# An attention block and an eight-expert layer on one core: batch 0 in another order, squared scores kept in PSUM

**Profile.** The page is one execution under the profiler, slowest core; times in us unless marked ns, Lnnn a source line. Parts: engine busy times, 40 slices in busy tenths (PEclk is TensorE's granted clock), DMA queues, the critical chain, the costliest instruction groups (busy, mean ns, idle before and its releaser), DMA issues.

```text
span 633.0 us, 9662 instructions
## 1 busy us (share of the span) xinstructions
PE 609.9 (96%) x3004; PEld 509.7 (81%) x3004; DVE 493.1 (78%) x905; ACT 386.2 (61%) x664; POOL 309.2 (49%) x357
## 2 busy tenths in 40 slices
PE   7988999999999999999999999999999999999993
PEld 7766788878888878888878888888878888887882
DVE  6789967799957899967899878887685858576756
ACT  4684445674536674626685525668687786868661
POOL 5577403775403775404875120872736446462422
PEclk9999999999999999999999999999999999999999
DMA  8103001004000104001005107358465664876202
GB/s 266 57 1 101 0 1 35 33 2 134 1 1 34 34 2 133 0 0 66 1 24 175 43 9 166 100 92 225 32 220 43 205 83 166 128 143 166 95 1 99
DMA packets 45251, 49.32 MB, mean 78 GB/s; under 512 B 6433, under 2 KB 40993, under 8 KB 45217
## 3 DMA queue, kind: packets, MB, share of 16 engines
q1 hardware_dynamic: 44512, 47.97, 29.5%
q10 hardware_dynamic: 704, 0.93, 0.6%
HBM read 40.10 MB, written 8.80 MB: 77 GB/s over the span
## 4 chain that ended last, share of the span: by engine, by line
PE 76%; DVE 7%; ACT 7%; issue 3%; DMA 3%; POOL 3%; SPq 0%; ACTq 0%; POOLq 0%; DVEq 0%
PE A L59 15%; PE A L61 15%; PE A L60 15%; PE W L59 10%; PE W L61 10%; PE W L60 10%; DVE kt L1274 1%; DMA out<-xr 1%; DVE kn_lo L1260 1%; ACT l L974 1%; ACT h L1004 1%; PE W L1811 1%; DMA ratio_row<-ratios 1%; PE W L1606 1%; DMA xin<-in_x 1%
## 5 line engine op out<-in xcount | busy, mean ns | idle before, releaser
L830 ACT ACTIVATE kn_hi<-kt 128x512 fp32r<-128x512 f32 x64 | 40.4, 631 | 111.6 <-DVE kt L1274 111.4
L59 PE MATMUL A<-kn_hi,v_lo 128*128 128x512 f32 x256 | 101.2, 395 | 3.8 <-DVE kn_lo L1260 3.6
L61 PE MATMUL A<-kn_hi,v_hi 128*128 128x512 f32 x256 | 99.8, 390 | 0.0
L60 PE MATMUL A<-kn_lo,v_hi 128*128 128x512 f32 x256 | 99.7, 390 | 0.0
L1449 DVE TENSOR_TENSOR h_lo<-h,h_hi 128x512 fp32r<-128x512 f32 x64 | 48.1, 760 | 45.3 <-ACT h L1004 40.4
L1003 ACT ACTIVATE h_hi<-A,b1c 128x512 fp32r<-128x512 f32 x64 | 44.4, 693 | 39.0 <-PE A L61 32.0
L59 PEld LDWEIGHTS A<-kn_hi,v_lo 128*128 128x128 f32 x256 | 48.0, 188 | 19.0 <-DVE kn_lo L1260 7.1
L1260 DVE TENSOR_TENSOR kn_lo<-kt,kn_hi 128x512 fp32r<-128x512 f32 x64 | 51.7, 807 | 14.8 <-ACT kn_hi L830 12.1
L688 POOL TENSOR_TENSOR w_lo<-w_raw,w_hi 128x512 fp32r<-128x512 f32 x32 | 46.4, 1452 | 33.8 <-ACT w_hi L1030 33.8
L1269 DVE SCALAR_TENSOR_TENSOR kt<-W,bias 128x512 f32<-128x512 f32 x64 | 43.8, 684 | 21.9 <-PE W L61 21.9
L61 PEld LDWEIGHTS A<-kn_hi,v_hi 128*128 128x128 f32 x256 | 48.1, 188 | 10.3
(11 more groups left out here) (226 smaller groups left out, 1728.9 us busy)
## 6 DMA issues: line engine op xcount, KB each, us to landing
w_raw<-in_w SPq DMA_DIRECT2D x16, 1024.0 KB, 8.0
xres<-in_x SPq DMA_DIRECT2D x8, 512.0 KB, 3.5
x_dram<-xres SPq DMA_DIRECT2D x8, 512.0 KB
xf<-x_dram SPq DMA_DIRECT2D x16, 256.0 KB, 4.6
xr<-x_dram SPq DMA_DIRECT2D x16, 256.0 KB
out<-xr SPq DMA_DIRECT2D x14, 256.0 KB, 8.4
xin<-in_x SPq DMA_DIRECT2D x3, 1024.0 KB, 5.9
ratio_row<-ratios SPq DMA_DIRECT2D x8, 256.0 KB, 4.9
```

The costliest lines, as they stand in the source:

```text
L59: nc.tensor.matmul(out, w_lo, x_hi, start=start, stop=False)
L60: nc.tensor.matmul(out, w_hi, x_lo, start=False, stop=False)
L61: return nc.tensor.matmul(out, w_hi, x_hi, start=False, stop=stop)
L830: nc.scalar.activation(kn_hi[:, n % KR, :], kt[:, n % 2, :], ACT.Copy).then_inc(kn_hi_ready, 1)
```

**Starting point.**

- median of 3 runs: 636.72 us (635.79 to 637.2)
- profiled execution: its time, its span: 634.79 us, 633.0 us
- TensorE (PE) busy: 609.9 us (96%), 3004 matmuls
- VectorE (DVE) busy: 493.1 us (78%)
- ScalarE (ACT) busy: 386.2 us (61%)
- GpSimd (POOL) busy: 309.2 us (49%)
- granted TensorE clock: 0.998 of full speed

**Task.**

```python
x0 = norm(x)
xn = norm(x0) * ln_w + ln_b
uv = silu(xn @ uv_w.T + uv_b)            # u: 512, v: 512, base: 128 columns
q, k = rope(base * gamma[0] + beta[0]), rope(base * gamma[1] + beta[1])
kernel = square(relu(q @ k.T / sqrt(128) + bias[rel]))
a = (u * (kernel @ v)) @ o_w.T + o_b + x0
x = x + norm(a)
# then an attention projection, eight experts (256 -> 1024 -> 256, gelu),
# a last projection with gelu, and x = x + norm(of it)
```

**Modification.** In batch 0 the lists of ScalarE and VectorE are put in another order: the v tiles no longer wait for the splits of the u and base weights, the third v tile comes behind the base, statistics and low parts are interleaved in another way, and some work of the attention steps moves to later steps. GpSimd makes the low part of the u weights in two halves, behind VectorE's last normalised tiles, takes over `ow_lo`, and does the additions of its `shortcut` behind the first half of the next batch's normalisation. In all batches `squared` writes to the PSUM bank of the scores, and `kn_high` and `kn_low` read it there; so `scores` waits for `kn_ready`, where it waited for `t_ready`.

```diff
@@ GpSimd, batch 0
                 k_low(0, 1)
+                pool.wait_ge(ow_hi_ready, 1)
+                nc.gpsimd.tensor_tensor(ow_lo[:, :, :], ow_raw, ow_hi[:, :, :].bitcast(f32), ALU.subtract
+                                        ).then_inc(ow_split, 1)
                 q_sin(0, 1)
@@ GpSimd, stage2
-                shortcut(b)
+                if not is_first(b):
+                    shortcut(b)
                 if ahead:
                     for h in range(NH):
                         normalise(b + 1, h)
                         normalise_once(b + 1, h)
+                        if is_first(b) and h == 0:
+                            shortcut(b)
@@ GpSimd, ahead of stage 1
             pool.wait_ge(uvw_u_hi, 1)
-            nc.gpsimd.tensor_tensor(uvw_lo[:, :, 0:E], uvw_raw[:, :, 0:E], uvw_hi[:, :, 0:E].bitcast(f32),
-                                    ALU.subtract).then_inc(uvw_u_split, 1)
+            pool.wait_ge(first_hat, 3)
+            for half in range(2):
+                es = slice(half * E // 2, (half + 1) * E // 2)
+                nc.gpsimd.tensor_tensor(uvw_lo[:, :, es], uvw_raw[:, :, es], uvw_hi[:, :, es].bitcast(f32),
+                                        ALU.subtract).then_inc(uvw_u_split, 1)
@@ ScalarE, all batches
-                nc.scalar.activation(kn_hi[:, n % KR, :], kt[:, n % 2, :], ACT.Copy).then_inc(kn_hi_ready, 1)
+                nc.scalar.activation(kn_hi[:, n % KR, :], W[n % 2][:, :], ACT.Copy).then_inc(kn_hi_ready, 1)
@@ ScalarE, first_stage1
-                act.wait_ge(uvw_u_split, 1)
-                act.wait_ge(uvw_b_split, 1)
-                act.wait_ge(uvw_v_split, 2)
                 first_v_tile(0)
                 first_v_tile(1)
-                first_v_tile(2)
                 first_xn(2)
                 first_base_half(0)
+                act.wait_ge(uvw_v_split, 2)
+                act.wait_ge(uvw_b_split, 1)
+                act.wait_ge(uvw_u_split, 2)
                 first_u_tile(0)
                 first_u_tile(1)
+                first_v_tile(2)
+                first_u_tile(2)
                 first_v_tile(3)
+                first_u_tile(3)
                 high(0, 0, q_staged, tq, q_hi, q_hi_ready)
-                first_u_tile(2)
-                first_u_tile(3)
@@ VectorE, all batches
-                nc.vector.tensor_tensor(kn_lo[:, n % KR, :], kt[:, n % 2, :], kn_hi[:, n % KR, :].bitcast(f32),
+                nc.vector.tensor_tensor(kn_lo[:, n % KR, :], W[n % 2][:, :], kn_hi[:, n % KR, :].bitcast(f32),
                                         ALU.subtract).then_inc(kn_ready, 1)
...
-                dve.wait_ge(kn_ready, 16 * b + max(n - 1, 0))
+                dve.wait_ge(kn_staged, 16 * b + max(n - 1, 0))
...
-                nc.vector.scalar_tensor_tensor(kt[:, n % 2, :], kt[:, n % 2, :], 0.0, kt[:, n % 2, :],
+                nc.vector.scalar_tensor_tensor(W[n % 2][:, :], kt[:, n % 2, :], 0.0, kt[:, n % 2, :],
                                                ALU.max, ALU.mult).then_inc(kn_staged, 1)
@@ VectorE, stage2
-                    if n in (1, 2) and is_first(b):
-                        first_v_low(n + 5)
-                    if n == 2 and is_first(b):
+                    if n == 3 and is_first(b):
                         rope_q(0, 1)
-                    if n == 3 and is_first(b):
+                    if n == 4 and is_first(b):
+                        first_v_low(6)
                         rope_q_sum(0, 1)
-                    if n == 4 and is_first(b):
-                        dve.wait_ge(ow_hi_ready, 1)
-                        nc.vector.tensor_tensor(ow_lo[:, :, :], ow_raw, ow_hi[:, :, :].bitcast(f32),
-                                                ALU.subtract).then_inc(ow_split, 1)
+                    if n == 5 and is_first(b):
+                        first_v_low(7)
                         low(0, 1, q_hi_ready, tq, q_hi, q_lo, q_ready)
...
-                    if n == 5:
+                    if n == (6 if is_first(b) else 5):
                         dve.wait_ge(xin_loaded, 16 * (b + 2))
                         stats(b + 1, 0)
-                    if n == 6:
+                    if n == (7 if is_first(b) else 6):
                         stats(b + 1, 1)
@@ TensorE, stage 1 of batch 0
                 first_uv("u1")
+                pe.wait_ge(uvw_u_split, 2)
@@ TensorE, stage1(c) and scores(b, n)
-                    pe.wait_ge(t_ready, 16 * c)
+                    pe.wait_ge(kn_ready, 16 * c)
...
-                    pe.wait_ge(t_ready, 16 * b + n - 1)
+                    pe.wait_ge(kn_ready, 16 * b + n - 1)
```

More of the change, by code:

```diff
@@ L377, in _ @@
             sp.dma_start(b2c[:, :], b2).then_inc(b_loaded, 16)
-            sp.wait_ge(v_ready, TT)
             def half(b, h, ahead):
+                if ahead and is_first(b):
+                    sp.wait_ge(x1_ready, TT * (b + 1))
+                    sp.dma_start(xin[:, :, :], x_v[b + 1]).then_inc(xin_loaded, 16)
+                    sp.wait_ge(v_ready, TT)
                 sp.wait_ge(x2_stored, 32 * b + 16 * h)
                 sp.dma_start(xres[:, :, :], xh_v[b, h]).then_inc(xres_loaded, 16)
-                if ahead:
+                if ahead and not is_first(b):
                     sp.wait_ge(x1_ready, TT * (b + 1))
@@ L927, in stage2 @@
                         high(0, 1, k_staged, tk, k_hi, k_hi_ready)
+                        act.wait_ge(ow_loaded, 16)
+                        nc.scalar.activation(ow_hi[:, :, :], ow_raw, ACT.Copy).then_inc(ow_hi_ready, 1)
                     if n in (1, 2):
@@ L930, in stage2 @@
                             shortcut(b, (n - 1) * TH + t)
-                    if n == 3 and is_first(b):
-                        act.wait_ge(ow_loaded, 16)
-                        nc.scalar.activation(ow_hi[:, :, :], ow_raw, ACT.Copy).then_inc(ow_hi_ready, 1)
-                    if n == 4 and is_first(b):
+                    if n == 5 and is_first(b):
                         high(0, 1, q_staged, tq, q_hi, q_hi_ready)
@@ L1123, in stats, with first_raw_stats @@
                 last.then_inc(stats_ready, 1)
+            def first_raw_stats(a, b):
+                for t in range(a, b):
+                    last = nc.vector.bn_stats(raw6[:, t, :], xin[:, t, :])
+                return last
             def first_stats(c):
                 a, b = chunk_tiles[c]
-                for t in range(a, b):
-                    last = nc.vector.bn_stats(raw6[:, t, :], xin[:, t, :])
-                last.then_inc(first_raw, 1)
+                if c < 2:
+                    first_raw_stats(a, b).then_inc(first_raw, 1)
                 dve.wait_ge(first_raw, c + 1)
@@ L1147, in first_hats, with first_xn_low @@
                 last.then_inc(first_hat, 1)
-            def first_xn_low(c):
+            def first_xn_low(c, k):
                 a, b = chunk_tiles[c]
[L1151 to L1155, removed]
+                dve.wait_ge(first_staged, KH * c + k + 1)
+                nc.vector.tensor_tensor(xn_lo[:, k, a * P:b * P], chunk_copy[c][k],
+                                        xn_hi[:, k, a * P:b * P].bitcast(f32), ALU.subtract
+                                        ).then_inc(first_ready, 1)
             def first_v_bias(i):
@@ L1278, in first_stage1 @@
                 first_v_bias(0)
+                first_v_bias(1)
                 first_hats(2)
@@ L1282, in first_stage1 @@
                                         uvw_hi[:, :, 2 * E:].bitcast(f32), ALU.subtract).then_inc(uvw_b_split, 1)
-                first_v_bias(1)
                 first_v_bias(2)
+                first_v_bias(3)
                 first_v_low(0)
-                first_v_bias(3)
                 first_v_low(1)
-                first_v_low(2)
-                first_xn_low(2)
+                first_xn_low(2, 0)
+                first_xn_low(2, 1)
                 dve.wait_ge(rope_loaded, 32)
                 rope_q(0, 0)
+                first_v_low(2)
+                first_v_bias(4)
+                rope_q_sum(0, 0)
                 first_v_low(3)
-                rope_q_sum(0, 0)
-                first_v_bias(4)
+                first_v_bias(5)
                 low(0, 0, q_hi_ready, tq, q_hi, q_lo, q_ready)
-                first_v_bias(5)
+                first_v_bias(6)
                 first_v_low(4)
-                first_v_bias(6)
+                first_v_bias(7)
                 first_v_low(5)
-                first_v_bias(7)
                 dve.wait_ge(bias_loaded, 16)
@@ L1343, in stage2 @@
                         if n == 9:
+                            if is_first(b):
+                                dve.wait_ge(ow_split, 1)
                             gate(b, 0)
@@ L1534, in _ @@
             first_hats(1)
-            first_xn_low(0)
+            first_xn_low(0, 0)
+            first_xn_low(0, 1)
+            first_xn_low(1, 0)
             dve.wait_ge(xin_loaded, 16)
+            first_raw_stats(TH, TH + 2)
+            first_xn_low(1, 1)
```

(2 more changed lines are left out.)

**Forecast.** TensorE was taken to bound the kernel, busy 609.9 of 633.0 us, so only filling its gaps helps. Terms 2.7 + 2.7 - 0.9 gave 4.5 us gained, from 636.7 to 632.2 us, range 629.8 to 635.3.

**Outcome.** The edit saved 0.8% of the run time.

The changed kernel took 632.51 us (median of 20 executions, 629.8 to 635.78), the kernel before 637.27 us (20 executions, 635.4 to 643.2). The ratio is 0.992, with a 95% interval of 0.9903 to 0.9937: 4.8 us faster, where 4.5 us from 636.7 to 632.2 were predicted.

What follows compares the result with a forecast made beforehand.

Steps and rivals of the forecast that it cites:

- Ahead of the first scores: Batch 0 before the first scores: base about 3 us earlier closes the 2.16 us wait and most smaller gaps, 2.7 us gained.
- The attention steps of batch 0: First attention steps, VectorE the limit: PSUM squares, ow's low part moved, later statistics and shortcut fill 2.7 us of TensorE's gaps.
- The price of the scores' later start: Batches 1 to 3: scores wait for the low part of the step two before, 0.9 us lost.
- The way to a slower kernel: Scores' wait bites in most of 64 steps, PSUM-written squares run slower: 6 us or more lost, 639 us; slower 0.04.

**Why the prediction was right, and in what it was not.**

The time was right: 632.2 us was forecast and 632.51 measured, 4.5 us gained against 4.8. Places in batch 0 are counted below from the start of the first v product of each trace. Term by term:

**Ahead of the first scores: 2.7 us forecast, 2.5 measured.** The prediction said that four normalised tiles were slowed by GpSimd's subtraction beside them, and that ScalarE waited for a split it didn't need, so that the base (the projection that q and k are made of) and with it k came late; it expected the base 3 us earlier. The traces agree: the tiles went from 3.45 to 1.37 us, the base came 2.96 us earlier, the wait for k went from 2.16 to 0.26. With the new stage-1 order alone the kernel took 631.94 us against 635.22 before, and its trace keeps the same 2.5 us up to the experts. ScalarE's lines, before and then after:

```profile
21.80 0.76 ACT L791 ACTIVATE xn_hi<-A,col 128x512 fp32r<-128x512 f32 x1
...
24.45 0.69 ACT L812 ACTIVATE base<-W,col 128x512 f32<-128x512 f32 x1
```

```profile
19.10 0.78 ACT L803 ACTIVATE xn_hi<-A,col 128x512 fp32r<-128x512 f32 x1 [0.85 <-PE A L1660]
...
21.77 0.70 ACT L824 ACTIVATE base<-W,col 128x512 f32<-128x512 f32 x1
```

Both steps of that account count. TensorE began to transpose the normalised tiles at 18.30 us before and at 17.97 after, which from the first v product is 6.52 and 5.91 us: only 0.6 us earlier, as their faster run is partly used up by other work of VectorE that now lies ahead of them. ScalarE took the transposed tiles up at 10.02 us before, when it was through with three v tiles that had started late, and at 7.04 after, when it sat waiting for them. With only GpSimd's wait behind the tiles taken out of the changed kernel, and ScalarE as in the changed one, the tiles took 3.27 us again, the base came 1.88 us later (but still 1.08 earlier than before the change), the first scores 3.1 us later, and the ratio to the kernel before went from 0.992 to 0.9972. By my estimate 1.6 of these 3.1 us are TensorE's lower clock behind a wait (eight matmuls 0.43 us apart instead of 0.23), which the kernel before did not have there. ScalarE's removed waits were not tried alone.

**The attention steps of batch 0: 2.7 us forecast, 3.3 measured, but mostly for another reason.** VectorE was the limit there, as forecast. But the prediction put reading the squares (the squared scores) from PSUM first, and GpSimd's later shortcut last. The low part fell to 0.69 us, as it said, yet squares in PSUM alone gave 1.1 us in batch 0 and no measurable time (ratio 0.9997, 0.9978 to 1.0017), and the changed kernel without them still had a ratio of 0.9937. The main cause in these steps is that GpSimd's 9 us of shortcut additions no longer run while VectorE is the limit: with them put back in their old place, batch 0 took 2.8 us longer in the trace, and all the other changes to these steps together were then worth 0.5 us. The ratio was 0.995 (0.9908 to 0.9992), which overlaps the changed kernel's 0.9903 to 0.9937, so this rests on the trace. These are lines of the kernel before, and then where the additions lie after:

```profile
54.18 1.18 POOL L562 TENSOR_TENSOR x1o<-x1o,ob_row 128x256 f32<-128x256 f32 x1
...
58.83 1.75 DVE L1358 TENSOR_TENSOR ow_lo<-o,ow_hi 128x1024 fp32r<-128x1024 f32 x1
...
61.66 1.22 DVE L1274 SCALAR_TENSOR_TENSOR kt<-kt 128x512 f32<-128x512 f32 x1
...
64.32 0.50 PE L59 MATMUL A<-kn_hi,v_lo 128*128 128x512 f32 x1 [1.67 <-DVE kn_lo L1260]
```

```profile
67.03 6.07 POOL L565 TENSOR_TENSOR x1o<-x1o,ob_row 128x256 f32<-128x256 f32 x8
```

ow's low part (that of the output weights) on GpSimd was worth 0.9 us. These three, 1.1, 2.8 and 0.9 us, each taken from the whole, add up to 4.8, more than the 3.3 us that all of the work moved and changed there gives: they depend on each other. The squares' 1.1 us, for one, arise in the changed kernel almost all behind the tenth score tile, where the additions now run. What the later additions are worth by themselves, in the kernel before, was not tried. So that 2.7 us came near 3.3 was in part luck.

**The price of the scores' later start: 0.9 us forecast, 0.7 measured, in another place.** The prediction had it at the start of batches 1 to 3. There the wait only moved from the attention products to the scores: from batch 1's second score tile to batch 3's it is 186.32 us before and 186.16 after. All of the price is in batch 3, whose attention steps also hold the first expert's work on VectorE: from its second score tile to the third up product of the first expert it is 69.83 us before, 70.66 after, 69.84 in the changed kernel without PSUM squares. The gap opens in its last four score tiles; the longest wait of the scores for the low part there is 0.23 us. So the PSUM squares gain 1.1 us and give 0.7 back.

**The way to a slower kernel did not come.** The prediction saw it in squares that run slower when written to PSUM, and in a wait that bites in most of the 64 steps. Squares written to PSUM have a median of 692 ns (685 before), ScalarE's copies of them 596 ns in the mean (631 before). The new wait costs 0.7 us in batch 3 and next to nothing before it: its longest, 0.96 us in batch 0, falls where the kernel without PSUM squares waits 0.91 us for its attention product instead, and one tile later the two are level.

The main cause of the 4.8 us is, then, that two long pieces of GpSimd's work no longer overlap VectorE's where VectorE sets the pace: its additions behind the critical attention steps (TensorE's 1.67 us wait is gone; 2.8 us lost in batch 0 when they are put back), and its subtraction behind the normalised tiles in stage 1 (3.45 to 1.37 us; the gain went from 0.8% to 0.3% when it was put back beside them). In stage 1 ScalarE's list, freed of a wait and a v tile, has a part in it that was not measured by itself. The kernel before shows how they collide:

```profile
41.40 1.29 POOL L583 TENSOR_TENSOR tk<-tk,cosT 128x512 f32<-128x512 f32 x1
42.65 1.75 POOL L585 TENSOR_TENSOR tks<-tks,sinT 128x512 f32<-128x512 f32 x1
```

GpSimd's product starts at 41.40 us, and its next instruction at 42.65; VectorE's subtraction for the low part starts at 41.49 and takes 1.76 us, until 0.6 us after 42.65, while the scaling with an input in PSUM keeps 0.68 us beside GpSimd. By the Trainium skill, "SBUF — State Buffer", section "SBUF: two separate sides", VectorE's instructions with two SBUF inputs and GpSimd's that read SBUF take an exclusive lock on a shared pair of ports, and whoever comes second waits for the whole instruction. The traces agree: 1.76 us is what is left of GpSimd's instruction plus its own 0.6.

**What to carry to other kernels.**

Where VectorE sets the pace, look first at what GpSimd runs beside it, and move the GpSimd work that nobody is waiting for; here, each put back from the changed kernel, that was worth 2.8 us in batch 0, and the low part of the output weights, taken off VectorE's list, 0.9. VectorE's low-part subtraction with one input in PSUM was not slowed by GpSimd (at most 0.69 us in all 64 steps, up to 1.76 with both inputs in SBUF), but a bank that is held longer delayed the scores that fill it next by 0.7 us in batch 3, so weigh both. Compare traces at marks along the program: the two profiled spans, 633.0 and 634.0 us, hid a gain of 5 us.

**What the runs showed of the hardware that was not expected.**

- TensorE's clock fell after a short wait. After 2.08 us (with GpSimd's subtraction beside the normalised tiles again) the granted clock was 0.50, the level of 1.2 GHz, from 21 us to 23.4, and matmuls started 0.43 us apart instead of 0.23; after 2.42 us at 476 us in the changed kernel it was 0.58 in the mean of the next 2.6 us. After the 2.16 us wait at 37.9 us in the kernel before it stayed at 1.00. So a wait of 2 us was followed by a further loss of about 1.6 us (an estimate from eight matmuls at the wider spacing) in one trace, and by none in another.
- The same work behind the third up product of the first expert took from 240.0 us (the changed kernel without the PSUM squares) to 247.4 us (the changed kernel with ow's low part on VectorE) in the profiled executions. In the longest two, the changed kernel with 246.2 us and the last named, TensorE waited the same 2.42 us near 476 us, for subtractions of VectorE that began 0.03 and 0.11 us behind GpSimd's result addition and took 4.59 and 4.51 us. In the other six profiles this pair began about 1.5 us ahead of that addition and took 1.47 us. What decides which executions meet it was not found.
